# Zero products before the opening of a two-layer block, and a new order of its statistics, index chain and scale groups

### Which function is being tuned?

```python
xn = layernorm(x)                               # x: 4 x 512 x 512
y = conv(xn, conv_w) + conv_b                   # 3 taps, 512 -> 3 x 128
q, k, v = split(y)
...
x = x + attention(q, k, v) @ proj_w + proj_b + ffn_with_adapters(xn)
xn = layernorm(x)
w_gu = scales[g_idx] * (nibbles(qweight) - (nibbles(qzeros)[g_idx] + 1))
...
x = x + attention(xn) + (silu(gate) * up) @ w_d   # gate, up from xn @ w_gu
```

### Which lines change?

GpSimd clears a tile `blank` (128 x 512, bfloat16). TensorE multiplies it by itself 18 times ahead of the transposes of x, and twice after those of tile 0 and of tile 2; the result goes to a bank that the convolution starts anew. DVE starts with the statistics of tile 0 and puts the steps of the index chain between the statistics; `choose` (the tile `near`) comes after the copies of `xT`. The turn of `near` moves behind block 1 of the convolution, and the groups of scales move from behind blocks 1, 3, 5 to behind 2, 4, 6. GpSimd does its first indirect gather after the reciprocal roots.

```diff
--- before.py
+++ after.py
@@ -162,6 +162,7 @@
         ("probT", [P, 2, HG * P], F32), ("qh", [P, NPAIR, L], F32), ("vh", [P, NBLK, H0 * DH0], F32), ("a", [P, L], F32),
         ("har", [P, NT, AR], F32), ("hT", [P, L], F32), ("brow", [P, D], F32)))
     o, brow2, neg = at.row(at.stage + KEYS_AT + 6 * GU_COLS, (("o", [P, NPAIR, L], F32), ("brow2", [P, D], F32), ("neg", [P, HG * P], BF16)))
+    blank = at("blank", [P, D], BF16, at.stage + KEYS_AT + 6 * GU_COLS)
     tab, = at.row(at.stage + 4 * (KD * LC + 3 * L + 2 * NPAIR * L), (("tab", [P, GU_COLS // 2], F32),))
     near, chosen = at.row(at.stage + 4 * (KD * LC + 3 * L + 2 * NPAIR * L + 3 * HG * P + 2 * HG * P + NPAIR * L), (
         ("near", [P, KD, P // KD], F32), ("chosen", [P, P], F32)))
@@ -200,7 +201,7 @@
     res_in, packed_in = sem("res_in"), [sem(f"packed_in{k}") for k in range(KD)]
     gu_in = [sem(f"gu_in{k}") for k in range(KD)]
     tab_in, choice_chain, group_full, group_out = (sem(n) for n in "tab_in choice_chain group_full group_out".split())
-    zeroed, kh_zeroed, mhalf_set, brow_ready = sem("zeroed"), sem("kh_zeroed"), sem("mhalf_set"), sem("brow_ready")
+    blank_set, zeroed, kh_zeroed, mhalf_set, brow_ready = sem("blank_set"), sem("zeroed"), sem("kh_zeroed"), sem("mhalf_set"), sem("brow_ready")
     index_chain, index_ready, gu_nib, gu_z_turned, gu_z_split, gu_sum = (
         sem(n) for n in "index_chain index_ready gu_nib gu_z_turned gu_z_split gu_sum".split())
     gu_made, base_read = keep["gu_made"], sem("base_read")
@@ -217,6 +218,7 @@
     res_ready, base_full, x1_ready, st1_done = sem("res_ready"), keep["base_full"], sem("x1_ready"), keep["st1_done"]
 
     N_CONST = 4
+    N_WARM, N_BRIDGE = 18, 2
 
     S_ROUTER = (0, 1, 2, 3, 4, 5)
     R_STEPS = 13
@@ -226,7 +228,7 @@
 
     SELECTED = 2
     GROUPS = ((0, 512), (512, 1024), (1024, GU_COLS // 2))
-    GROUP_AFTER = (1, 3, 5)
+    GROUP_AFTER, TURNED_AFTER = (2, 4, 6), 1
     S_GATHER = {1: 3}
     S_RESIDUAL = 4
     S_ADAPTERS = 7
@@ -329,16 +331,16 @@
             first, table = (GU_COLS, gu_zeros) if k < SELECTED else (0, gu_table)
             pool.indirect_dma_start(gu[:, k, first:GU_ROW], None, table, bass.IndirectOffsetOnAxis(idx[:, k:k + 1], 0)).then_inc(gu_in[k], 16)
 
+        pool.memset(blank[:], 0.0).then_inc(blank_set, 1)
         pool.memset(mv[:], 0.0).then_inc(zeroed, 1)
         pool.memset(mhalf[:], -0.5).then_inc(mhalf_set, 1)
         pool.memset(near[:], 0.0).then_inc(mhalf_set, 1)
         pool.wait_ge(mhalf_set, 2)
-        pool.wait_ge(index_ready, 1)
-        gather(0)
         for n, c in enumerate((slice(0, 1), slice(1, NTC))):
             pool.wait_ge(ve_ready, n + 1)
             pool.tensor_tensor(rstd[:, c], veps[:, c], mhalf[:, c], ALU.pow).then_inc(rstd_ready, 1)
-        for k in range(1, SELECTED):
+        pool.wait_ge(index_ready, 1)
+        for k in range(SELECTED):
             gather(k)
         pool.wait_ge(xn_ready, NTC)
         for half in range(2):
@@ -420,8 +422,6 @@
         act.dma_start(xin[0:P, 1, :], x[P:2 * P, :]).then_inc(x_in[1], 16)
         for r in range(KD):
             act.dma_start(tab[P // KD * r:P // KD * r + G_GU, :], gu_table[:, r % 2 * GU_COLS // 2:(r % 2 + 1) * GU_COLS // 2]).then_inc(tab_in, 16)
-        act.wait_ge(choice_chain, 2)
-        act.activation(chosen[:], ps[:, XT, 0:P], ACT.Copy).then_inc(choice_chain, 1)
         def projected(t):
             act.wait_ge(wo_done, t + 1)
             act.activation(a[:, t * P:(t + 1) * P], ps[:, mm_bank("wo"), t * P:(t + 1) * P], ACT.Identity, bias=bias(B_O)).then_inc(a_ready, 1)
@@ -429,6 +429,8 @@
         for k in range(0, KD, 2):
             act.wait_ge(xt_done, k + 1)
             act.activation(xT[:, k, :], ps[:, XT + k, 0:LC], ACT.Copy).then_inc(xT_act, 1)
+        act.wait_ge(choice_chain, 2)
+        act.activation(chosen[:], ps[:, BASE + 1, 0:P], ACT.Copy).then_inc(choice_chain, 1)
         for n in range(len(GROUPS)):
             spread_out(n)
         act.wait_ge(const_in, 16 * N_CONST)
@@ -481,12 +483,17 @@
 
             dve.wait_ge(zeroed, 1)
             stats_of(0)
+            index_read()
+            moments_of(0)
+            index_below()
+            guarded(0, 1, 1)
             stats_of(1)
-            moments_of(0)
-            guarded(0, 1, 1)
+            index_wrapped()
             stats_of(2)
             moments_of(1)
+            index_bounded()
             moments_of(2)
+            index_made()
             guarded(1, NTC, 2)
             for t in range(NTC):
                 v = xin[0:tile_rows(t), t, :]
@@ -501,22 +508,30 @@
                 e = dve.tensor_scalar(near[:, 2 * k:2 * k + 2, 0:G_GU], groups, gf[:, k:k + 1], None, ALU.is_equal)
             e.then_inc(choice_chain, 1)
 
-        def indices():
-
-            def step(n, ins):
-                ins.then_inc(index_chain, 1)
-                dve.wait_ge(index_chain, n)
-
+        index_parts = ((slice(0, KD), G_GU), (slice(KD, KD + FT), G_D))
+
+        def index_read():
             dve.wait_ge(index_loaded, 16)
-            step(1, dve.tensor_copy(gf[:], gi))
-            parts = ((slice(0, KD), G_GU), (slice(KD, KD + FT), G_D))
-            for c, g in parts:
+            dve.tensor_copy(gf[:], gi).then_inc(index_chain, 1)
+
+        def index_below():
+            dve.wait_ge(index_chain, 1)
+            for c, g in index_parts:
                 e = dve.tensor_scalar(gn[:, c], gf[:, c], 0.0, float(g), ALU.is_lt, ALU.mult)
-            step(2, e)
-            step(3, dve.tensor_tensor(gf[:], gf[:], gn[:], ALU.add))
-            for c, g in parts:
+            e.then_inc(index_chain, 1)
+
+        def index_wrapped():
+            dve.wait_ge(index_chain, 2)
+            dve.tensor_tensor(gf[:], gf[:], gn[:], ALU.add).then_inc(index_chain, 1)
+
+        def index_bounded():
+            dve.wait_ge(index_chain, 3)
+            for c, g in index_parts:
                 e = dve.tensor_scalar(gf[:, c], gf[:, c], 0.0, float(g - 1), ALU.max, ALU.min)
-            step(I_STEPS, e)
+            e.then_inc(index_chain, 1)
+
+        def index_made():
+            dve.wait_ge(index_chain, I_STEPS)
             dve.tensor_copy(idx[:], gf[:]).then_inc(index_ready, 1)
 
         def odd_keys(hg):
@@ -615,12 +630,12 @@
 
         keep["tile_steps"] = (tile_sum, tile_moments)
 
-        indices()
-        choose()
         norm()
         for k in range(1, KD, 2):
             dve.wait_ge(xt_done, k + 1)
             dve.tensor_copy(xT[:, k, :], ps[:, XT + k, 0:LC]).then_inc(xT_dve, 1)
+        choose()
+
         def prepared(k):
             gu_nibbles(dve, k)
             gu_turned(dve, k)
@@ -669,7 +684,18 @@
                     gu_scaled(dve, SELECTED, half)
 
     def on_pe(pe):
+        def idle_products(n):
+            for _ in range(n):
+                pe.matmul(ps[:, MM, :], blank[:, 0:P], blank[:], start=True, stop=True)
+
+        def choice_turned():
+            pe.wait_ge(choice_chain, 1)
+            pe.transpose(ps[:, BASE + 1, 0:P], near[:].rearrange("p r g -> p (r g)"), idf[:]).then_inc(choice_chain, 1)
+
         def transposes_in():
+            pe.wait_ge(blank_set, 1)
+            idle_products(N_WARM)
+            pe.wait_ge(ident_in, 16)
             for t in range(NTC):
                 pe.wait_ge(xn_ready, t + 1)
                 for k in range(KD):
@@ -677,6 +703,8 @@
                     last = pe.transpose(ps[:, XT + k, t * P:t * P + r], xin[0:r, t, k * P:(k + 1) * P], idf[0:r, 0:r])
                     if t == NTC - 1:
                         last.then_inc(xt_done, 1)
+                if t != 1:
+                    idle_products(N_BRIDGE)
 
         def scales_chosen(n):
             first, end = GROUPS[n]
@@ -684,6 +712,7 @@
                 own = slice(P // KD * r, P // KD * r + G_GU)
                 if n == 0:
                     pe.wait_ge(tab_in, 16 * KD)
+                    pe.wait_ge(choice_chain, 3)
                     pe.wait_ge(xT_act, r // 2 + 1)
                     pe.wait_ge(xT_dve, (r + 1) // 2)
                 else:
@@ -705,6 +734,8 @@
                         last = pe.matmul(ps[:, CONV[m], 0:L], w_conv[:, c + m * W:c + (m + 1) * W], xT[:, k, j:j + L], start=first, stop=end)
                         if end:
                             last.then_inc(conv_full, 1)
+                    if j * KD + k == TURNED_AFTER:
+                        choice_turned()
                     if j * KD + k in GROUP_AFTER:
                         scales_chosen(GROUP_AFTER.index(j * KD + k))
 
@@ -838,10 +869,6 @@
                 last = pe.transpose(ps[:, mm_bank("hT"), t * P:(t + 1) * P], har[:, t, 0:ER], idf[:])
             last.then_inc(hT_full, 1)
 
-        pe.wait_ge(ident_in, 16)
-        pe.wait_ge(choice_chain, 1)
-        pe.transpose(ps[:, XT, 0:P], near[:].rearrange("p r g -> p (r g)"), idf[:]).then_inc(choice_chain, 1)
-        pe.wait_ge(choice_chain, 3)
         transposes_in()
         convolution()
         project_q(0)
```

### What does the profiler show before the change?

The page is one execution under the profiler, slowest core; times in us unless marked ns, Lnnn a source line. Parts: engine busy times, 40 slices in busy tenths (PEclk is TensorE's granted clock), DMA queues, the critical chain, the costliest instruction groups (busy, mean ns, idle before and its releaser), DMA issues.

```text
span 180.3 us, 3104 instructions; the slowest of 8 cores (178.3 to 180.3 us)
## 1 busy us (share of the span) xinstructions
PE 161.9 (90%) x1205; PEld 124.9 (69%) x1205; DVE 110.2 (61%) x194; ACT 71.1 (39%) x180; POOL 87.1 (48%) x72
## 2 busy tenths in 40 slices
PE   0299999999989999868999999995999999999992
PEld 0165678787755757544976958882978788899960
DVE  1848329326784779862797544789996795431323
ACT  2010660634684446222002672999323345222110
POOL 1693000000262298952694375552953589740870
PEclk9999999999999999996999999999999999999999
DMA  6899999999998504334182257996000000000003
GB/s 148 215 338 340 318 296 318 345 322 322 273 236 211 179 14 108 114 109 131 18 202 45 87 172 188 237 220 150 0 4 4 2 4 0 0 4 0 0 0 116
DMA packets 10386, 26.10 MB, mean 145 GB/s; under 512 B 1618, under 2 KB 4946, under 8 KB 9604
## 3 DMA queue, kind: packets, MB, share of 16 engines
q1 hardware_dynamic: 8756, 18.70, 36.7%
q0 software_dynamic: 1296, 6.85, 13.5%
q10 hardware_dynamic: 320, 0.36, 0.8%
HBM read 23.81 MB, written 2.10 MB: 144 GB/s over the span
## 4 chain that ended last, share of the span: by engine, by line
PE 75%; DVE 9%; ACT 7%; issue 3%; DMA 2%; POOLq 1%; POOL 0%; ACTq 0%; DVEq 0%
PE ps L705 11%; PE ps L1245 7%; PE ps L1326 5%; PE ps L1274 4%; PE ps L1305 4%; PE ps L1253 4%; PE ps L769 4%; PE ps L1306 4%; PE ps L1307 4%; PE ps L1264 3%; PE ps L807 3%; PE ps L819 2%; PE ps L784 2%; DVE dpk L1164 2%; PE ps L1302 2%
## 5 line engine op out<-in xcount | busy, mean ns | idle before, releaser
L352 POOL TENSOR_TENSOR prob<-prob,rsum 128x512 f32<-128x512 f32 x8 | 8.9, 1110 | 41.6 <-DVE rsum L594 41.6
L990 POOL TENSOR_TENSOR gu_lo<-gu,gu_hi 128x1024 fp32r<-128x1024 f32 x8 | 20.2, 2532 | 15.4 <-ACT gu_hi L1052 15.4
L1305 PE MATMUL ps<-x_hi,gu_hi 128*128 128x256 f32 x64 | 19.9, 310 | 0.6 <-DVE h L1179 0.6
L705 PE MATMUL ps<-xT,w_conv 128*128 128x256 f32 x72 | 19.2, 427 | 0.2 <-ACT xT L431 0.2
L705 PEld LDWEIGHTS ps<-xT,w_conv 128*128 128x128 f32 x72 | 14.9, 212 | 4.7 <-issue 2.1
L1306 PE MATMUL ps<-x_lo,gu_hi 128*128 128x256 f32 x64 | 18.0, 282 | 0.0
L1307 PE MATMUL ps<-x_hi,gu_lo 128*128 128x256 f32 x64 | 18.0, 281 | 0.0
L270 DVE SCALAR_TENSOR_TENSOR gu<-pk,gu 128x1408 f32<-128x1408 uint8 x8 | 12.5, 1619 | 6.5 <-ACT gu L383 6.4
L1174 DVE SCALAR_TENSOR_TENSOR gs<-th,ps 128x256 f32<-128x256 f32 x11 | 4.6, 419 | 19.2 <-ACT th L1074 19.2
L407 ACT ACTIVATE prob<-ps,nmx 128x128 f32<-128x128 f32 x32 | 11.3, 366 | 11.5 <-DVE nmx L588 11.4
L1245 PE MATMUL ps<-xT,w 128*128 128x128 f32 x128 | 15.1, 277 | 0.7 <-ACT xT L1078 0.5
(11 more groups left out here) (152 smaller groups left out, 353.8 us busy)
## 6 DMA issues: line engine op xcount, KB each, us to landing
w<-w_in SPq DMA_DIRECT2D x3, 1024.0 KB, 12.9
w_rest<-w_rest_in SPq DMA_DIRECT2D x5, 512.0 KB, 19.8
w_conv<-w_conv_in SPq DMA_DIRECT2D x4, 576.0 KB, 11.1
qk_dram<-qk SPq DMA_DIRECT2D x8, 192.0 KB, 2.7
qb<-qk_dram SPq DMA_DIRECT2D x6, 256.0 KB, 5.8
kb<-qk_dram SPq DMA_DIRECT2D x6, 256.0 KB, 9.2
pk<-gu_packed_in SPq DMA_DIRECT2D x4, 352.0 KB, 11.3
w_rest<-w_rest_in SPq DMA_DIRECT2D x1, 1024.0 KB, 20.9
```

The lines of the kernel that those rows point to most:

```text
L705: last = pe.matmul(ps[:, CONV[m], 0:L], w_conv[:, c + m * W:c + (m + 1) * W], xT[:, k, j:j + L], start=first, stop=end)
L990: pool.tensor_tensor(gu_lo[:, :, 2 * m * P:2 * (m + 1) * P], v, gu_hi[:, (m - SPLIT) % N_HI, :, :].bitcast(F32), ALU.subtract).then_inc(s_ ...
L1305: pe.matmul(bank, high, x_hi[:, k, :], start=(k == 0), stop=False)
```

### How long did it take before?

| what | us |
|---|---|
| median of 3 runs | 183.1 |
| lowest and highest | 182.16, 201.08 |
| the profiled execution's own time | 182.1 |
| its span, slowest core | 180.3 |
| spans of the eight cores | 178.3 to 180.3 |
| PE busy in the span | 161.9 (90%) |
| DVE, ACT, POOL busy | 110.2, 71.1, 87.1 |
| mean granted TensorE clock, seven cores, the eighth | 1.000, 0.991 |

### What happened to the run time?

Change in run time: +9.1%.

The changed kernel takes 199.0 us (198.56 to 199.63, five executions) against 183.1 us before; the ratio is 1.091, with a 95% interval of 1.086 to 1.097. Its profiled execution took 198.94 us, with a span of 196.2 us on its slowest core. In all five executions some pairs of neighbouring cores, two or three pairs of the four, have a mean granted TensorE clock of about 0.84, and the kernel is as slow as these are. Of the kernel before, one execution in 31 was above 184 us, the 201.08 us of its first table; this lower clock is therefore told here as an effect of the change and not left out as a disturbance.

A forecast was written before the change was run, and what follows sets the result against it. TensorE was taken to bound the opening, first waiting for normalised x, then by its own pace. Gains of 2.7 + 0.5 - 0.25 = 3.0 us from near 182.8 us gave 179.9 us, range 178.3 to 182.0.

The forecast's parts named there:

- The zero products bring the first twelve matmuls from 5.49 to 2.79 us: Opening of the convolution: with TensorE kept busy from about 1.3 us, its first twelve matmuls gain 2.7 us.
- The convolution starts 0.5 us earlier: Ahead of the convolution: faster transposes, mostly offset by bridging products and the wait for x, give 0.5 us in all.
- The 2.7 us: First twelve matmuls of the convolution: 2.7 us gained, all on the chain, by starting at full pace.
- The turn of the choice: Now inside the convolution, it was to add about 0.25 us.
- Sum 3.0 us: Whole opening: 2.7 us for pace plus 0.5 for the earlier start less 0.25 for the turn gives 3.0 us.
- 3 us fit ahead of the adapters' weights: Behind the convolution: weights land at 32.6 us, their products start at 36.28, so 3.7 us of slack holds the gain.
- Later the chain is mostly TensorE and follows: After the adapters: the rest of the kernel was to move earlier with the opening, keeping the 3.0 us.
- The strongest way to the other side is that the pace does not rise, 185.5 us: Opening: zero products leave the pace at half, so the kernel takes about 185.5 us; slower had chance 0.04.
- Its 0.9 and 1.5 us: If the pace stays low: zero products end 0.9 us past the first transpose; bridges and turn add 1.5 us.

### Why was the prediction wrong?

**The main cause.** The change makes the convolution, eight cores' dense products of real float32 data, start at TensorE's full pace right out of products of zeros and short transposes. About 4 us later (13.9 us on core 0, against a start at 10.15 us) the granted clock of two or three of the four pairs of neighbouring cores falls from 1.00 to 0.81 and stays there for about 160 us. In the profiled execution the pairs so held need 194.7 to 196.2 us and the pair that is not 176.1 and 176.7 us; the slowest core sets the time, 199.0 us. Over all runs, a convolution of real data that started at or nearly at full pace brought the fall in 19 of 24 executions; the kernel before and the four kernels in which it started otherwise had one such time in 59. With the zero products taken out and the new order kept, the kernel took 182.5 us, with no such fall. With all the zero products kept and zeros as the input of the convolution it took 179.6 us. With real and zero products in turn in the first four blocks it took 184.4 us. And with the zero products kept but a wait ahead of the convolution, so that it started at a granted clock of 0.50 and rose from there, it took 190.4 us, with no clock at 0.81; its later start (16.2 us on core 0 instead of 10.2) and its half pace are what is left to make it longer, but their shares were not taken apart. Where the same wait stood ahead of the transposes, so that the convolution started at full pace on most cores, it took 210.8 us, with four, six or all eight cores slowed.

The counts per kernel are small (four executions with the zero input and four with the wait ahead of the convolution), and these two and the kernel with mixed products ran on another chip than the kernel with the wait ahead of the transposes. On the chip of these three, the kernel before with the zero products and its groups of scales one block later brought the fall in three executions of five.

So it is neither TensorE's busy time nor its full pace as such. The kernel before runs the same convolution at full pace too, after about a dozen matmuls at half pace, and only one of its 31 executions was as slow. The half pace is not the only safe way in either: behind four blocks of mixed real and zero products the dense real products went on at full pace without a fall. What fits all runs is that the step from light to dense real work counts, from zeros straight to real data at full pace. This reading is inferred from them; that the fall depends on the values multiplied and on how the convolution is entered is what they show. That the quantity behind it is the current drawn is not shown here.

The Trainium skill, in "TensorE: Matmul & The Clock Gate", section "Seeing it yourself", tells of a peak-current limiter that takes a die to 13/16 of the clock when three of its cores run dense matmuls, and says that "all-zero or all-ones operands don't trip it either". By that rule the changed kernel would be held at 0.81, as it is; the level (0.81) and the part about zeros (179.6 us with a zero input) agree with the runs. Two things differ, and there the measurement decides: cores 4 and 5 were at 0.81 while 6 and 7 of the same die stayed at 1.00, and the kernel before has eight cores on dense matmuls at 1.00.

**Step by step.**

- "The zero products bring the first twelve matmuls from 5.49 to 2.79 us": right; they took 2.73 us on core 0.
- "The convolution starts 0.5 us earlier": 10.80 us on core 7 instead of 11.22, so 0.4 us there; on core 0 it was 10.15 instead of 11.63. In the middle of the eight cores it was 10.5 instead of 11.8, 1.3 us earlier: the 0.5 us was sized on a core that had been among the first to start. The 2.7 us was at the upper end in turn, as the first twelve matmuls before took 4.2 to 5.5 us from core to core. The turn of the choice cost 0.11 us on the chain, not 0.25.
- "Sum 3.0 us": right for a core at a clock of 1.00. On core 7 the adapters' products start at 33.25 us instead of 36.28, and the spans of cores 6 and 7, 176.7 and 176.1 us, lie 3 us below the 179.5 us in the middle of the cores before. The kernel with a zero input, all cores at about 1.00, gained 3.4 us.
- "3 us fit ahead of the adapters' weights": just about. On core 6 these landed at 33.7 us and not at 32.6, and TensorE waited 1.0 us for the load of the value weights ahead of them.
- "Later the chain is mostly TensorE and follows": this is the step that failed. It took for granted that TensorE keeps the clock it had before. What follows a TensorE chain also follows its clock: twelve matmuls of the convolution went from 2.79 to 3.37 us, the adapters' products from 1.97 to 2.35, and over the whole kernel core 0 came out 196.0 - 176.1 = 19.9 us behind core 7, with the same instructions. That is more than six times the 3 us gained.
- "The strongest way to the other side is that the pace does not rise, 185.5 us": the wrong rival. (Its 0.9 and 1.5 us give 185.2 us from the 182.8 us that the forecast starts from; 185.5 counts from 183.1.) The pace rose as planned, and that it rose ahead of the real data was the trouble. The table of times held a hint, one execution of 201.08 us among three, 18 us above the others, which is the distance that the changed kernel's slowed cores show; its clock was not recorded. It was put aside as noise, and the question what could make such a time the rule was not asked.

One reading of the page needs care. The windows before the change show a granted clock of 1.00 from 0 us on, although the first twelve matmuls of the convolution take 5.49 us. In the run with the wait ahead of the convolution, twelve matmuls of the same form take the same 5.49 us in windows that show 0.50. So the first stretch before was at 1.2 GHz as well, and the 1.00 there most likely means only that no change of the clock had been recorded yet. The prediction took the pace from the matmuls and was right to do so.

### What carries over to other kernels?

Warming TensorE with products of zeros does give its pace, here 3 us, but on eight cores it can take away the slow start that lets dense real products rise gently, and the price is a clock held at 0.81 for about 160 us, here most of the kernel. Before such a change is kept, look at the span and the granted clock of every core in several executions, not at one: the zero products alone gave 181 us twice and 199 to 200 us twice. If a warm start is wanted, zeros mixed into the first real blocks are one way that kept every core at full clock (184.4 us, ten executions), though here it gained nothing, and the zero products need a bank of their own, as in the run they spoiled the first sums. Count what that costs against the start at half pace, which costs up to 2.7 us.

### What did the runs show of the hardware?

- The lower clock came to pairs of neighbouring cores, (0, 1), (2, 3), (4, 5) or (6, 7), not the same set in every execution, and never to one core of a pair.
- Once there, it lasted 160 to 161 us in every trace that has it, wherever in the kernel it began: on core 0 of the changed kernel from between 13.5 and 14 us to between 173.5 and 174 us, with 60 zero products and the wait ahead of the transposes on core 7 from between 24.5 and 25 us to between 184 and 184.5 us, with 18 products and that wait on core 0 from between 26 and 26.5 us to 187.5 us. It went through stages with much and with little DMA, and ended while TensorE was busy. What sets that length stays open. One execution with the 60 products has cores 6 and 7 at mean clocks of 0.90 and 0.89, so there it held for a shorter part of the run; no trace of it was kept.
- It took 2.79 us of matmuls to 3.37 us, a factor of 1.21, close to 1/0.81 = 1.23; but the kernel as a whole lost only a ninth (195.6 against 176.4 us), as part of its chain is not TensorE's.
- In the kernel with the wait ahead of the transposes, after an idle stretch at 0.50, transposes and four zero products ran from 16.9 to 20.7 us on core 0, and the clock was back at 1.00 when the convolution began there.
- A mean clock of 0.99 is one short stretch at 0.50: on core 7 of the kernel before (0.991) about 3 us between 81 and 85 us.
- Zeros as the moving operand of the first block's convolution, base projection and adapters, with real weights loaded, kept eight cores at 0.99 or above through the whole kernel, in four executions of four.
- Open: why the zero products alone bring the fall in half the executions, and with the scale groups later in three of five, but the whole change in all five; and what decides which pairs fall. In the one trace of the zero products alone, an execution without the fall, one core of the eight began its convolution partly at 0.50 (twelve matmuls in 3.57 us), which the traced execution of the changed kernel has on none.
